# Rounding expert weights four units ahead instead of three

**Profiler page.** The page is one execution under the profiler, slowest core; times in us unless marked ns, Lnnn a source line. Parts: engine busy times, 40 slices in busy tenths (PEclk is TensorE's granted clock), DMA queues, the critical chain, the costliest instruction groups (busy, mean ns, idle before and its releaser), DMA issues.

```text
span 433.8 us, 6773 instructions
## 1 busy us (share of the span) xinstructions
PE 424.5 (98%) x2456; PEld 363.5 (84%) x2456; DVE 341.7 (79%) x664; ACT 251.9 (58%) x428; POOL 106.6 (25%) x148
## 2 busy tenths in 40 slices
PE   8999999999999999999999999999999999999994
PEld 6978988888887788887888888888888888888883
DVE  5875655766667679889898889898999999998872
ACT  4667535534643656567566656666666666656640
POOL 7062071252328438102000200300300300300331
PEclk9999999999999999999999999999999999999999
DMA  8998994414676285685955966874885884975611
GB/s 262 337 334 254 298 221 156 169 38 141 230 140 250 99 287 175 216 317 177 287 185 181 243 218 183 237 253 153 207 301 176 245 277 158 263 253 172 165 37 42
DMA packets 27624, 90.41 MB, mean 208 GB/s; under 512 B 2656, under 2 KB 8800, under 8 KB 27584
## 3 DMA queue, kind: packets, MB, share of 16 engines
q1 hardware_dynamic: 24288, 81.96, 58.8%
q0 software_dynamic: 3296, 7.95, 8.5%
HBM read 75.78 MB, written 14.12 MB: 207 GB/s over the span
## 4 chain that ended last, share of the span: by engine, by line
PE 86%; DVE 5%; DMA 3%; POOL 1%; ACT 1%; issue 1%; SPq 1%; POOLq 0%; DVEq 0%
PE PJ L511 11%; PE T L511 11%; PE PJ L513 6%; PE T L513 5%; PE T L308 3%; PE PJ L295 3%; PE PJ L297 3%; PE PJ L296 3%; PE SC L620 3%; PE SC L622 3%; PE SC L621 3%; PE SC L341 2%; PE SC L325 2%; PE SC L329 2%; PE SC L327 2%; PE R L620 2%
## 5 line engine op out<-in xcount | busy, mean ns | idle before, releaser
L1066 DVE TENSOR_TENSOR ul<-ng,uh 128x1536 fp32r<-128x1536 f32 (+1 forms) x64 | 111.4, 1741 | 6.4 <-ACT uh L788 3.5
L788 ACT ACTIVATE uh<-ng 128x1536 fp32r<-128x1536 f32 x64 | 94.6, 1478 | 1.5 <-DMA ng<-in_units 1.5
L511 PE MATMUL PJ<-eb,uh 128*128 128x512 f32 (+2 forms) x248 | 83.1, 383 | 0.6 <-DVE eb L1066 0.6
L511 PE MATMUL T<-eb,uh 128*128 128x512 f32 (+2 forms) x248 | 83.6, 384 | 0.0
L513 PE MATMUL T<-eb,ul 128*128 128x256 f32 (+2 forms) x248 | 67.3, 271 | 0.0
L513 PE MATMUL PJ<-eb,ul 128*128 128x256 f32 (+2 forms) x248 | 67.1, 270 | 0.0
L1649 POOL DMA_INDIRECT out<-ys,yidx x14 | 24.5, 1750 | 160.3 <-ACT ys L988 158.1
L511 PEld LDWEIGHTS PJ<-eb,uh 128*128 128x128 f32 x248 | 46.6, 188 | 8.8 <-issue 1.0
L511 PEld LDWEIGHTS T<-eb,uh 128*128 128x128 f32 x248 | 46.6, 188 | 8.2
L513 PEld LDWEIGHTS T<-eb,ul 128*128 128x128 f32 x248 | 47.0, 190 | 1.3
L513 PEld LDWEIGHTS PJ<-eb,ul 128*128 128x128 f32 x248 | 47.0, 190 | 1.3
(11 more groups left out here) (271 smaller groups left out, 928.3 us busy)
## 6 DMA issues: line engine op xcount, KB each, us to landing
ng<-in_units SPq DMA_DIRECT2D x64, 768.0 KB, 4.8
vs<-in_ctxn SPq DMA_DIRECT2D x8, 768.0 KB, 4.9
kTs<-in_ctxT SPq DMA_DIRECT2D x8, 750.0 KB, 7.9
slots<-zero SPq DMA_DIRECT2D x8, 514.0 KB, 11.9
xe<-slots SPq DMA_DIRECT2D x8, 514.0 KB, 4.2
wTs<-in_weights SPq DMA_DIRECT2D x8, 512.0 KB, 8.2
xt<-in_x SPq DMA_DIRECT2D x7, 256.0 KB, 14.4
out<-xt SPq DMA_DIRECT2D x7, 256.0 KB, 4.4
```

Of the source, the lines that this page charges most:

```text
L511: nc.tensor.matmul(o[:, 0:2 * c].rearrange("p (h s) -> p h s", h=2), wh, both[:, k, :, 0:c], start=k == 0, stop=False)
L788: nc.scalar.activation(o, i, ACT.Copy).then_inc(s, 1)
L1066: v.tensor_tensor(o, whole, hi.bitcast(F32), ALU.subtract).then_inc(s, 1)
```

**Timings so far.**

| what | value |
|---|---|
| profiled execution / its span | 435.63 us / 433.8 us |
| TensorE busy (matmul) | 424.5 us, 98% |
| VectorE / ScalarE busy | 341.7 us, 79% / 251.9 us, 58% |
| chain that ended last, TensorE / VectorE / DMA / ScalarE | 86% / 5% / 3% / 1% |
| rounding `uh<-ng` on ScalarE, 64 times | 1478 ns each; 1.5 us idle before, for the transfer of `ng` |
| split `ul<-ng,uh` on VectorE (one group with other shapes) | 1741 ns each; 6.4 us idle before, 3.5 of it for ScalarE's `uh` |
| TensorE idle before `PJ<-eb,uh` | 0.6 us, for VectorE's `eb` |
| transfer `ng<-in_units`, from issue to landing | 4.8 us, median of 64 |

**Task.**

```python
x = x + xattn(layernorm(x), ctx)            # x 8x112x512, ctx 8x375x512
h = layernorm(x).reshape(-1, 512)           # 896 tokens
top_v, top_i = top_k(softmax(h @ gate.T), 2)     # 8 experts
top_v = top_v / top_v.sum(-1)
for gu, dp, w in experts:                   # gu 2048x512, dp 512x1024
    g, u = split(h @ gu.T, 2)
    acc += w[:, None] * ((silu(g) * u) @ dp.T)
return x + acc
```

**Patch.**

`LH` is the new distance of ScalarE's rounding: one more than `LG`, which VectorE's split and SyncE's loads keep. After the silu of unit u ScalarE now rounds unit u+4, and after the first silu it rounds units 3 and 4 in a row.

```diff
         LG = 3
+        LH = LG + 1
...
                         silu(it, u)
-                        if more or u + LG < UB:
-                            hi_u(it, u + LG)
+                        if more or u + LH < UB:
+                            hi_u(it, u + LH)
                     elif more:
                         silu(it + 1, 0)
-                        hi_u(it + 1, LG)
+                        hi_u(it + 1, LH)
...
             silu(0, 0)
             hi_u(0, LG)
+            hi_u(0, LH)
             for j in range(NE // 2 - 1):
                 experts(j)
...
                 silu(NE // 2, 0)
                 hi_u(NE // 2, LG)
+                hi_u(NE // 2, LH)
```

**Outcome.** New time over old: 1.0055, so slower.

The changed kernel takes 438.43 us, the median of 18 runs (436.81 to 439.23), against 435.94 us for the kernel before in 18 runs beside it: a ratio of 1.0055, 95% interval 1.0043 to 1.0068, so 0.55% or about 2.5 us slower. The profiled execution took 438.02 us, its span is 436.2 us.

The account below looks back on a forecast made before the run. TensorE was taken to bound the expert stage, busy for all of every 20 us stretch from 200 us on. The sum was 437.0 + 2.4 - 0.2 = 439.2 us, range 437.6 to 440.8.

Parts of the forecast that it names:

- the split's wait for the rounding: Expert stage from 200 us on: a split waiting less for ScalarE is worth nothing, so the steady state neither gains nor loses.
- unit 7's rounding would hold up unit 4's silu: First expert: ScalarE, free at 178.6, stands until 184.03; unit 4's gate copy, at 179.90 before, starts only at 185.5.
- The path from the start of the gate copy to the end of the remainder: First expert, unit 4: a copy of 0.36 us, then 2.26 from VectorE's sum to the end of its remainder.
- two small index operations on VectorE: In unit 4's path to the hidden activations: already done by then, shortening it by some 0.1 to 0.3 us.
- The size of TensorE's wait before unit 4's down product: First expert: activations ready at about 188.0, TensorE wants them at 185.59, so it stands for 2.4 us.
- nothing absorbs the shift at the second expert's start: The next expert's input already comes 0.6 us late for TensorE, so the shift of VectorE's later work is not absorbed.
- perhaps 0.2 us: Waits for rounding that may fall away, taken off the forecast sum.
- The two roundings in a row at the start: Start of the expert stage: they fall where ScalarE waits for VectorE anyway.
- The margin of about a microsecond: Later transfers issued late in the expert stage have about a microsecond to spare.
- the other reason given: Later transfers issued late also have a full TensorE queue behind them.

Follow-up runs that it names:

- the six traces: One profiled execution each: kernel before (stage 264.06 us), changed (265.92), units 7 to 13 put back (263.76), unit 7 alone moved (267.56), changed and before with early loads (265.17, 263.25).

**Why the prediction was right, and which steps missed.**

The main cause of the loss is one rounding out of 64. The change put the rounding of unit 7 (the last eighth of the first expert's weights) ahead of unit 4's silu in ScalarE's program. These weights land late: in the changed kernel's trace attention's last scatter ended at 173.17, SyncE's reads of the experts' order and the issues of two token loads filled the time to 178.59, and only then came the load, which took 4.34 us. ScalarE waited 5.44 us for the transfer, and TensorE then 2.03 us for unit 4's activations, where it had not waited before. With units 7 to 13 rounded where they were before and the rest of the change kept the kernel took 435.53 us, as much as before (ratio 0.9997); with unit 7's rounding alone moved in the kernel before it took 438.74 us (ratio 1.0072). The changed kernel takes 438.43 us, 0.55% over the 435.94 us before. The forecast was slower, by 2.2 us, by this path.

- That the split's wait for the rounding was worth nothing, as TensorE is full: so it was. VectorE's idle time before the split went from 6.4 us to 0.0, and TensorE stayed full in each 20 us stretch from 200 to 420 us.
- That unit 7's rounding would hold up unit 4's silu, and that the path from there runs over the gate copy, VectorE's sum and the split of the activations to the down product: so it did. The path from the start of the gate copy to the end of the remainder was added up to 2.62 us and took 2.66 (184.35 to 187.01). The Trainium skill, page "PSUM — Partial Sum Buffer", section "Engine vs sequencer instructions", says that ScalarE, VectorE and GpSimd work through their queues strictly in order. This trace agrees: no later instruction passed the rounding in its 5.44 us.
- That two small index operations on VectorE would already be done by then, and shorten the path by 0.1 to 0.3 us (the forecast wait of 2.4 us takes off the least of it): they were not. They stand behind the gate's sum in VectorE's program and ran there at 185.08 and 185.27, so that the up sum started 0.61 us after the gate's (184.74 to 185.35), against 0.33 two units later, where no other instruction stands between (192.78 to 193.11).
- The size of TensorE's wait before unit 4's down product, forecast as 2.4 us, was 2.03 in the profiled execution of the changed kernel and 2.49 in that of the kernel with unit 7 alone moved. It depends on how late the transfer lands against TensorE's work. Before, the rounding ended 0.07 us before TensorE wanted the down product (185.52 and 185.59); in the changed kernel's trace, 0.59 before it (184.44 and 187.06 less 2.03).
- That nothing absorbs the shift at the second expert's start, save perhaps 0.2 us, was too little: TensorE's wait there shrank from 0.55 (196.52, before) to 0.16 us, by 0.39, and to none where unit 7 alone was moved. VectorE came off better than TensorE, since it splits unit 7 right behind the activations now, instead of after 1.59 us of waiting.
- The two roundings in a row at the start cost nothing in this pair of traces, as forecast: unit 1's silu started 5.04 us after unit 0's gate copy in both kernels (165.24 to 170.28 before, 164.51 to 169.55 after). Only ScalarE's time in hand shrank: it waited 1.38 us for VectorE's sum before, 0.25 after.
- The margin of about a microsecond, by which later transfers were to land before their rounding, was forecast too large. ScalarE waited for a transfer twice more in the stage, as its timeline shows:

```profile
250.34 1.49 ACT L789 ACTIVATE uh<-ng 128x1536 fp32r<-128x1536 f32 x1 [1.72 <-DMA ng<-in_units]
...
318.64 1.49 ACT L789 ACTIVATE uh<-ng 128x1536 fp32r<-128x1536 f32 x1 [2.38 <-DMA ng<-in_units]
```

  TensorE did not wait at either: there it takes a step of some 4.2 us (242.50 to 246.72 between two up copies before), and the hidden activations of the step were ready 2.15 us (254.41 and 256.56) and 1.14 us (322.51 and 323.65) before it came to them. That such waits do no harm was right, but for the other reason given, the work that TensorE still has before it.
- The predicted 439.2 us stands on the 437.0 us of the first three runs; the forecast difference was 2.2 us, the measured one 2.5. That the two are so close is in part luck: in the one pair of traces TensorE's waits grew by 1.64 us only. What the rest is made of is open. Some of it may be TensorE's clock, as the last section argues; and the end of the kernel varies from one execution to the next: behind the last scatter's issue the six traces took between 4.47 and 5.77 us, and the changed kernel's happened to be the longest.

**What to carry to other kernels.**

Moving work ahead on an engine that runs in program order moves its waits ahead too: before a prefetch is deepened, look for the one instance whose input comes late (the first behind a serial stretch, here SyncE's wait for the scatter and its reads of the order), and see what stands behind it in the queue and how much the bottleneck engine has in hand there. An idle time that a deeper lead removes is worth nothing where the busy time of the bottleneck is already the whole of each stretch. The transfers have to be issued further ahead in the same measure as their consumer, or the lead is spent in waiting; here one unit's earlier issue brought the changed kernel back to 436.28 us, though the first transfer behind the serial stretch, now unit 8's, still held up a rounding by 4.15 us. Whether fewer reads ahead of that first load would do the same was not tried.

**What the runs showed of the hardware.**

A short standstill of TensorE can cost a second time through its clock, as one trace suggests. In the profiled execution of the kernel with unit 7's rounding alone moved, TensorE stood for 2.49 us until 189.46; some 1 us after it had resumed, the granted clock fell to 0.50, 1.2 GHz, and was back at 2.4 GHz near 194. Its busy time by stretch (the column before the last two is the clock), then its timeline:

```profile
189.00:190.00 1.00, 0.54 (x2) 0.49 (x3) 1.00 (x2) 0.04 (x1) 0.00 (x0) 1.00 0.90 375
190.00:191.00 1.00, 1.00 (x5) 0.78 (x4) 1.00 (x2) 0.00 (x0) 0.00 (x0) 0.81 0.18 76
191.00:192.00 1.00, 1.00 (x4) 0.81 (x4) 1.00 (x4) 0.56 (x2) 0.00 (x0) 0.50 0.00 0
192.00:193.00 1.00, 1.00 (x5) 0.81 (x4) 0.93 (x4) 1.00 (x1) 0.00 (x0) 0.50 0.83 141
193.00:194.00 1.00, 1.00 (x5) 0.90 (x4) 0.97 (x3) 0.23 (x1) 0.00 (x0) 0.50 1.01 375
194.00:196.00 2.00, 2.00 (x14) 1.79 (x14) 1.67 (x3) 0.88 (x3) 0.00 (x0) 0.99 0.33 135
```

```profile
190.26 0.40 PE L620 MATMUL SC<-uh,hh 128*128 128x512 f32 x1
190.49 0.51 PE L621 MATMUL SC<-ul,hh 128*128 128x512 f32 x1
...
191.22 0.63 PE L511 MATMUL PJ<-eb,uh 128*128 128x512 f32 x1
...
194.13 0.28 PE L513 MATMUL PJ<-eb,ul 128*128 128x256 f32 x1
```

The matmuls from 190.49 to 194.13 took 3.64 us from start to start; the same ones took 2.10 us in the kernel before (186.52 to 188.62), so 1.54 us were lost on top of the wait. The Trainium skill, page "TensorE: Matmul & The Clock Gate", section "Part 1: The HAM clock gate", says that the gate passes either half or all of the 2.4 GHz pulses; the 0.50 and 1.00 of these rows agree, and 0.81 and 0.99 are means over stretches in which it changed. In the other five traces the clock read 1.00 all the way to TensorE's last matmul.

That the standstill brought the fall about is argued from this one trace. The changed kernel's profiled execution stood for 2.03 us and kept its full clock. Its 18 runs give only a mean clock: five with 0.991 or 0.992 took 438.91 to 439.23 us, and eight with 0.995 or more had a median of 437.96. In the 25 runs of the kernel before the mean was never under 0.994, and in the five traces without such a fall it was 0.994 to 0.999, with the low clock behind TensorE's last matmul alone. So the clock probably fell in some of the changed kernel's runs too, but none of those five was traced.
